# A language-model tower on one core: q's first half loaded behind stage one's second group, and one tree decision taken inside the next group's layer norm

## The chip, the cores and the metric

The kernel runs on one core of a Trainium2 chip. The metric is the device time of one execution in microseconds (us), the median of several runs. Engines are named as in the profile: PE is TensorE, PEld its weight load, DVE is VectorE, ACT is ScalarE, POOL is GpSimd, and SP is SyncE, which only issues transfers here.

## The reference, cut to what matters

```python
h = tok_weight[x] + (lora_A[x] @ lora_B) * 8 / sqrt(8)        # 16 x 256 tokens, 256 wide
# attention, 16 heads of 16
q, k, v = split(layernorm(h) @ Wattn + battn)
att = q @ k.T / 4 + einsum('bhtd,tsd->bhts', q, embk[rel])    # relative keys
att = softmax(causal(att))
y = att @ v + einsum('bhts,tsd->bhtd', att, embv[rel])        # relative values
h = h + y @ Wproj + bproj
# feed-forward: 8 trees of 255 nodes (depth 7)
logits = layernorm(h) @ W_in.T + b_in
decisions = logits > 0       # walk from the root of each tree; only nodes on the path count
out = h + (silu(logits) * on_path) @ W_out.T
```

## The kernel before

There are three stages, each over eight groups of 512 tokens (`G = 8`, `TILES = 4` tiles of 128 tokens).

Stage one embeds a group, normalises it and computes q, k and v. q and k are split by ACT and DVE into three bf16 parts and stored to the scratch tensor `qk_d` in HBM in four stores, u = 0 to 3 (`store_qkv`, line 467), v to `v_d` (line 470) and h to `h_d` (`store_h`, line 459). SP issues these in a fixed order, one group's body after the other (`body1`): the store of h for group g + 2, then the five stores of group g. DVE runs `front1(g + 2)` (h and the layer norm of the group after next, in which the third part of u = 0 is made at the hook `between`) among the splits of group g. The buffers `parts[u]` exist once for each u: ACT's `copy_qk(g, u)` (lines 671 and 674) waits on `parts_stored[u]`, that is until the store of the group before has landed.

Stage two is attention. It goes over halves of the batch (four sequences, that is two groups of stage one) and within a half over query parity (`par`): `q_stack[par]` holds the q of four sequences for one half of the positions. `start_q(half, par)` is six transfers of 256 KB (line 425), `start_k_a` six of 64 KB (line 435), `start_v` two of 512 KB (line 429). Before the change SP issues `start_q(0, 0)` and `start_k_a(0, 0)` behind the stores of group 6 and `start_q(0, 1)`, `start_v(0)` and `start_k_a(0, 1)` behind the stores of group 7, the last. Then it waits until everything of stage one has been stored and raises `stage1_done`, for which ACT waits ahead of its first write to `att_b`. PE begins stage two with `first2`: sixteen uses of `relative_keys` (line 1212, eight matmuls each) into four PSUM banks. The first waits for `q_loaded[0]`; use k from 4 on waits until use k - 4 has been copied out to `att_a`, even ones by ACT (line 739), odd ones by DVE (line 966). Then come the steps of attention: `scores` (lines 1232 and 1244), the maxima on DVE (line 954), the exponentials on ACT (line 727), the transposes (line 1254). In steps 4 to 14 the relative keys of the next pass go to `att_b`.

Stage three is the trees. For each group PE runs over p = 0 to 9: `logits(p)` (line 1398, twelve matmuls, the first six for m = 0), `combine(p - 2)` (line 1419, 24 matmuls), `reach(p)` (line 1407, two matmuls on the decisions). DVE's `decide(p)` (line 1073) makes the decisions from the logits of m = 0; ACT's `silus(p)` (line 818) and `high(p)` (line 826) follow `reach(p)`, and DVE's `low(p)` (line 1079) follows `high(p)`. At p = 3 DVE also does `front3(g + 1)`, the layer norm of the next group: statistics (lines 205, 209, 211), then a wait for the square root of ACT (`root3`, line 715, which ACT does after `high(3)`), then the reciprocal and its refinement (lines 214 to 218) and the normalised rows (line 220). In group 0 DVE and ACT also split the weights, and the tail of attention's last pass (`tail_norm`, line 984; PE's `tail_back`, line 1307) stands at p = 4 and 5.

Of the kernel before, what the change touches and what calls it, by code (L numbers as in the profile page):

```python
# [31 lines left out]
G = 8  # L32
# [8 lines left out]
PAR, DEPTH = 8, 7  # L41
# [13 lines left out]
def need(eng, sem, count):  # L55

    if not (isinstance(count, int) and count <= 0):
        eng.wait_ge(sem, count)
# [20 lines left out]
def beyond(g):  # L79

    return isinstance(g, int) and g >= G


def last(g):
    return isinstance(g, int) and g == G - 1


def first(g):
    return isinstance(g, int) and g == 0
# [21 lines left out]
def tower_kernel(nc, idx, tok_w, lora_a, lora_b, wattn, battn, vbias, wproj, bproj, embk_rev, embv_pad,  # L111
                 w_in, b_in, w_out, ident_in, tree_in, out):
    ctx = ExitStack()
    with ctx:
# [79 lines left out]
        def layer_norm(dve, call, src, st, mvt, lnt, dst, variance, std, done, chain, between=lambda: None):  # L194


            n = [call * LN_LINKS]

            def link(ins):
                n[0] = n[0] + 1  # L200
                ins.then_inc(chain, 1)
                dve.wait_ge(chain, n[0])

            for i in range(TILES):
                ins = nc.vector.bn_stats(st[:, i, :], src[:, i, :])  # L205
            link(ins)
            apart(dve, dve_waited)
            for i in range(TILES):
                ins = nc.vector.bn_aggr(mvt[:, i, :], st[:, i, :])
            link(ins)  # L210
            nc.vector.tensor_scalar(lnt[:, 0, :], mvt[:, :, 1], EPS, None, ALU.add).then_inc(variance, 1)
            between()
            dve.wait_ge(std, call + 1)
            link(nc.vector.reciprocal(lnt[:, 2, :], lnt[:, 1, :]))
            link(nc.vector.tensor_tensor(lnt[:, 3, :], lnt[:, 2, :], lnt[:, 2, :], ALU.mult))
            link(nc.vector.tensor_tensor(lnt[:, 3, :], lnt[:, 3, :], lnt[:, 0, :], ALU.mult))
            link(nc.vector.tensor_scalar(lnt[:, 3, :], lnt[:, 3, :], -0.5, 1.5, ALU.mult, ALU.add))
            link(nc.vector.tensor_tensor(lnt[:, 2, :], lnt[:, 2, :], lnt[:, 3, :], ALU.mult))
            for i in range(TILES):
                ins = nc.vector.tensor_scalar(dst[:, i, :], src[:, i, :], mvt[:, i, 0:1], lnt[:, 2, i:i + 1],  # L220
                                              ALU.subtract, ALU.mult)
            link_last = ins
            link_last.then_inc(done, 1)
# [126 lines left out]
        def tree_bank(p, m):  # L350

            return 2 + p % 2 * 2 + m
# [68 lines left out]
        def start_q(eng, half, par):  # L421
            for n, p in enumerate(Q_PARTS):
                src = qk_d[0, p, par, :, bass.ds(half * GT, GT)].rearrange("(h d) t -> d h t", d=HD)
                dst = q_stack[par][n:KS:len(Q_PARTS), :, :, :]
                eng.dma_start(dst.rearrange("d (h c) t b -> d h (c t b)", h=H), src).then_inc(q_loaded[par], 16)

        def start_v(eng, half):
            for u in range(2):
                eng.dma_start(v_in[u][:], half_rows(v_d, half, u)).then_inc(v_loaded, 16)

        def start_k_a(eng, half, slot):
            for n, p in enumerate(K_PARTS):
                src = qk_d[1, p, 0, slot * P:(slot + 1) * P, bass.ds(half * GT, GT)].rearrange("(h d) t -> d h t", d=HD)
                dst = k_stack[n:KS:len(K_PARTS), slot, :].rearrange("d (h t) -> d h t", h=H // 2)
                eng.dma_start(dst, src).then_inc(k_loaded[slot], 16)
# [11 lines left out]
        def _(sp):  # L447
# [8 lines left out]
            def store_h(g, half, par):  # L456
                sp.wait_ge(h_made, g + 1)
                apart(sp, sp_waited)
                sp.dma_start(rows(h_d, g), h_new[par][:]).then_inc(h_stored[par], 16)

            def store_qkv(g, half, par):
                for u in range(4):
                    sp.wait_ge(qk_part3, 4 * g + u + 1)
                    apart(sp, sp_waited)
                    dst = qk_d[u // 2, :, :, (u % 2) * P:(u % 2 + 1) * P, bass.ds(g * T, T)]
                    src = parts[u][:, :, :].rearrange("p n (j t) -> p (n j) t", j=2)
                    sp.dma_start(dst.rearrange("n j p t -> p (n j) t"), src).then_inc(parts_stored[u], 16)
                sp.wait_ge(v_copied, 2 * (g + 1))
                apart(sp, sp_waited)
                sp.dma_start(rows(v_d, g), v_out[par][:]).then_inc(v_stored[par], 16)  # L470

            def body1(g, half, par):
                if not beyond(g + 2):
                    store_h(g + 2, half + 1, par)
                store_qkv(g, half, par)
                if isinstance(g, int) and g == G - 2:

                    for s in parts_stored:
                        sp.wait_ge(s, 32)
                    start_q(sp, 0, 0)  # L480
                    start_k_a(sp, 0, 0)
                if last(g):
                    start_q(sp, 0, 1)
                    for s in v_stored:
                        sp.wait_ge(s, 16)
                    start_v(sp, 0)
                    start_k_a(sp, 0, 1)
# [367 lines left out]
        def _(dve):  # L855
# [89 lines left out]
            def front3(g, half, par, between=lambda: None):  # L945
                dve.wait_ge(h3_loaded[par], 16 * (half + 1))
                need(dve, x3_transposed, g)
                layer_norm(dve, g, h3[par], stats3, mv3, ln3, xn3, var3, std3, xn3_ready, chain3, between)
# [26 lines left out]
            def tail_norm(g, par, a):  # L975
                if a == 0:
                    flat = sums[par][:].rearrange("p h b -> p (h b)")
                    need(dve, h2_ready, 2 * g)
                    nc.vector.reciprocal(flat, flat).then_inc(inv_ready, 1)
                    dve.wait_ge(inv_ready, g + 1)  # L980
                dve.wait_ge(y_back, 2 * g + a + 1)
                for j in range(2):
                    b = 2 * a + j
                    ins = nc.vector.tensor_tensor(
                        yn[:, b, :].rearrange("p (h d) -> p h d", h=H),
                        ps[:, tail_bank(g), j * C:(j + 1) * C].rearrange("p (d h) -> p h d", h=H),
                        sums[par][:, :, b:b + 1].to_broadcast([P, H, HD]), ALU.mult)
                ins.then_inc(yn_ready, 1)

            def tail_proj(g, a):  # L990
                dve.wait_ge(proj_full, 2 * g + a + 1)
                nc.vector.tensor_tensor(yn[:, 2 * a:2 * a + 2, :], ps[:, tail_bank(g), :].rearrange("p (i c) -> p i c", i=2),
                                        bp[:, :].unsqueeze(1).to_broadcast([P, 2, C]), ALU.add).then_inc(proj_ready, 1)
# [75 lines left out]
            def decide(g, p):  # L1069
                dve.wait_ge(logit_full, WT * g + 2 * p + 1)  # L1070
                need(dve, reach_full, WT * g + 2 * (p - 1))
                b = small[:, 8 + 2 * p:9 + 2 * p]
                nc.vector.tensor_scalar(dec[p % 2][:], ps[:, tree_bank(p, 0), :], b, 0.0, ALU.add, ALU.is_gt).then_inc(dec_ready, 1)  # L1073
# [15 lines left out]
            def trees(g, half, par, following):  # L1089
                for p in range(PAR + 2):  # L1090
                    if first(g) and p in TAIL_BACK_AT:
                        tail_norm(G - 1, 1, TAIL_BACK_AT.index(p))
                    if first(g) and p in TAIL_PROJ_AT:
                        tail_proj(G - 1, TAIL_PROJ_AT.index(p) // 2)
                    if p < PAR:
                        decide(g, p)
                    if first(g) and p + 2 < PAR:
                        split_wi(p + 2)
                    if first(g) and p < PAR:
                        split_wo(p)  # L1100
                    if 1 <= p <= PAR:
                        low(g, p - 1)
                    if p == 3 and following:
                        front3(g + 1, half + par, 1 - par)
                    if p == (9 if first(g) else 8) and following:
                        low_x3(g + 1, 1 - par)
                finish(g, half, par)
                if following:
                    need(dve, out_stored[1 - par], 16 * (half + par))
# [393 lines left out]
```

## Time and profile before

| | |
|---|---|
| median of 3 runs | 1136.43 us (1136.36 to 1144.52) |
| the profiled execution's own time | 1137.65 us, its span 1135.8 us |
| PE busy | 1036.1 us, 91% of the span |
| DVE, ACT busy | 658.1 and 654.8 us, 58% each |
| mean granted TensorE clock | 0.977 of full speed |
| chain that ended last | PE 73%, DVE 9%, ACT 7%, issue 6%, DMA 2% |

Stage one runs to about 140 us, stage two to about 718 us, stage three to the end. Times below are us from the span's start. A row of the timeline is start, duration, engine, line, operation, what is written and read, the count, and in square brackets the idle time before it with what ended it. A row of the waits is the waiting line, what it waited for, us in total, times, longest. A row of the windows gives for a stretch the busy time of each engine, then the granted clock (1.00 is 2.4 GHz, 0.50 is 1.2 GHz), the busy share of the DMA engines and GB/s.

### The profile page before, as it was taken

To read this page: it belongs to the slowest core of one execution; us is meant where nothing else is said; L and a number is where in the kernel's file an instruction comes from. 1 tells how busy PE (TensorE), PEld (TensorE's weight loads), DVE (VectorE), ACT (ScalarE), POOL (GpSimd) and SP (SyncE) were. 2 spreads that over 40 slices of the span, in tenths; PEclk is the share of its full clock that TensorE was granted. 3 is DMA by queue.
4 is the path that set the end of the run, shared out by engine and by line. 5 is a ranking of instruction groups with operands and counts; after the bars stand their busy time and mean duration, and the time that the engine had idled before them with its cause. 6 is when DMAs were issued, how large, how long until landed. Compare 5 with 4: busy or idle time off the path is not lost.

```text
span 1135.8 us, 28707 instructions
## 1 busy us (share of the span) xinstructions
PE 1036.1 (91%) x11456; PEld 918.7 (81%) x11488; DVE 658.1 (58%) x1124; ACT 654.8 (58%) x1672; POOL 182.3 (16%) x208
## 2 busy tenths in 40 slices
PE   2999878998989989899998998999999999999998
PEld 1777677797978978789887888888888888888887
DVE  3799755676656766567765675654344534344432
ACT  1466757776676766667757666753443534343533
POOL 6765000121212212122121221201000000000000
PEclk9899969999999999999999999999999999999999
DMA  5487791635426354363552371301010110101000
GB/s 181 113 237 234 213 248 30 142 75 138 97 75 159 76 137 97 78 154 81 127 108 76 101 259 41 83 19 56 1 38 1 37 37 0 37 0 37 0 19 19
DMA packets 96224, 104.05 MB, mean 92 GB/s; under 512 B 9560, under 2 KB 88304, under 8 KB 95728
## 3 DMA queue, kind: packets, MB, share of 16 engines
q1 hardware_dynamic: 85616, 72.89, 23.1%
q0 software_dynamic: 10496, 29.58, 11.7%
q8 instruction: 81, 1.33, 0.5%
q14 instruction: 31, 0.25, 0.1%
HBM read 64.61 MB, written 37.75 MB: 90 GB/s over the span
## 4 chain that ended last, share of the span: by engine, by line
PE 73%; DVE 9%; ACT 7%; issue 6%; DMA 2%; POOL 1%; SPq 0%; DVEq 0%; ACTq 0%; POOLq 0%
PE ps L1419 15%; PE ps L1398 14%; PE ps L1291 8%; PE ps L1232 8%; PE ps L1212 7%; PE ps L1254 6%; PE ps L1271 4%; ACT probs L727 3%; PE ps L1244 3%; PE ps L1327 3%; PE ps L1407 2%; DVE xn L220 1%; PE ps L1136 1%; DVE stats L205 1%; ACT att_b L739 1%
## 5 line engine op out<-in xcount | busy, mean ns | idle before, releaser
L727 ACT ACTIVATE probs<-ps,neg_max 128x128 f32<-128x128 f32 (+1 forms) x512 | 240.0, 534 | 34.4 <-DVE neg_max L954 33.1
L818 ACT ACTIVATE acts<-ps,small 128x512 f32<-128x512 f32 x128 | 81.2, 686 | 221.1 <-remote 125.0
L954 DVE TENSOR_REDUCE neg_max<-ps 128x2 f32<-128x512 f32 (+1 forms) x192 | 133.0, 693 | 118.7 <-PE ps L1244 118.0
L1419 PE MATMUL ps<-wo_hi,m_hi 128*128 128x256 f32 x512 | 145.6, 284 | 0.0
L1419 PE MATMUL ps<-wo_lo,m_hi 128*128 128x256 f32 x512 | 144.9, 283 | 0.0
L1419 PE MATMUL ps<-wo_hi,m_lo 128*128 128x256 f32 x512 | 144.7, 283 | 0.0
L1212 PE MATMUL ps<-q_stack,r_stack 97*128 97x64 bf16 x1536 | 117.1, 234 | 24.6 <-ACT att_b L739 9.1
L1073 DVE TENSOR_SCALAR dec<-ps,small 128x512 bf16<-128x512 f32 x64 | 48.0, 750 | 138.7 <-PE ps L1398 138.6
L727 ACT ACTIVATION_READ_ACCUMULATOR probs<-ps,neg_max 128x1 f32 x512 | 127.1, 261 | 0.0
L1212 PEld LDWEIGHTS ps<-q_stack,r_stack 97*128 97x128 bf16 x1536 | 98.6, 112 | 32.6 <-ACT att_b L739 17.3
L1254 PE MATMUL ps<-ident,probs 128*128 128x128 f32 x768 | 120.2, 280 | 2.1 <-ACT probs L727 2.1
L1398 PE MATMUL ps<-x_hi,wi_hi 128*128 128x512 f32 x256 | 111.3, 435 | 0.7 <-DVE x_lo L1057 0.7
L1079 DVE TENSOR_TENSOR m_lo<-acts,m_hi 128x512 fp32r<-128x512 f32 x128 | 83.3, 693 | 31.0 <-ACT m_hi L826 31.0
L1398 PE MATMUL ps<-x_lo,wi_hi 128*128 128x512 f32 x256 | 100.8, 394 | 0.0
L1398 PE MATMUL ps<-x_hi,wi_lo 128*128 128x512 f32 x256 | 100.3, 392 | 0.0
L1419 PEld LDWEIGHTS ps<-wo_hi,m_hi 128*128 128x128 f32 x512 | 98.0, 191 | 2.0
L1419 PEld LDWEIGHTS ps<-wo_lo,m_hi 128*128 128x128 f32 x512 | 98.0, 192 | 1.9
L1419 PEld LDWEIGHTS ps<-wo_hi,m_lo 128*128 128x128 f32 x512 | 98.0, 191 | 0.0
L960 DVE COPY att_b<-ps 128x512 f32<-128x512 f32 x108 | 89.1, 825 | 10.5 <-PE ps L1254 10.5
L1232 PE MATMUL ps<-ident,att_b 128*128 128x128 f32 x512 | 88.7, 296 | 4.3 <-ACT probs L727 3.6
L1254 PEld LDWEIGHTS ps<-ident,probs 128*128 128x128 f32 x768 | 88.0, 145 | 3.7 <-ACT probs L727 2.6
L1232 PEld LDWEIGHTS ps<-ident,att_b 128*128 128x128 f32 x512 | 72.3, 206 | 18.5 <-issue 9.6
(124 smaller groups left out, 1928.3 us busy)
## 6 DMA issues: line engine op xcount, KB each, us to landing
qk_d<-parts SPq DMA_DIRECT2D x32, 384.0 KB, 3.1
q_stack<-qk_d SPq DMA_DIRECT2D x48, 256.0 KB, 5.8
k_stack<-qk_d SPq DMA_DIRECT2D x192, 64.0 KB, 2.8
k_stack<-qk_d SPq DMA_DIRECT2D x48, 128.0 KB, 6.4
h_d<-h_new SPq DMA_DIRECT2D x8, 512.0 KB, 3.5
v_d<-v_out SPq DMA_DIRECT2D x8, 512.0 KB, 5.1
v_in<-v_d SPq DMA_DIRECT2D x8, 512.0 KB, 6.1
y_d<-y1s POOLq DMA_DIRECT2D x32, 128.0 KB, 3.9
```

The source lines that it names most:

```text
L727: ins = nc.scalar.activation(pr[:, cols], sc[:, cols], ACT.Exp, bias=neg_max[:, x:x + 1], accum_out=sums[par][:, x // XB, x % XB:x % XB + 1])
L818: nc.scalar.activation(acts[p % 2][m][:], ps[:, tree_bank(p, m), :], ACT.Silu, bias=small[:, 8 + 2 * p + m:9 + 2 * p + m]).then_inc(acts_r ...
L954: nc.vector.tensor_reduce(neg_max[:, s * XP[par]:(s + 1) * XP[par]], ps[:, 2 + s % 2, :].rearrange("p (x s) -> p x s", x=XP[par]), AX.X, A ...
L960: nc.vector.tensor_copy(*columns_of(par, s)).then_inc(pt_copied[1], 1)
L1073: nc.vector.tensor_scalar(dec[p % 2][:], ps[:, tree_bank(p, 0), :], b, 0.0, ALU.add, ALU.is_gt).then_inc(dec_ready, 1)
L1079: nc.vector.tensor_tensor(m_lo[p % 2][m][:], acts[p % 2][m][:], m_hi[p % 2][m][:].bitcast(F32), ALU.subtract).then_inc(lo_ready, 1)
L1212: ins = nc.tensor.matmul(ps[:, a_bank(g, k), i * XS:(i + 1) * XS], r_stack[:, T - 1 - u:T - 1 - u + P], q_stack[par][:, :, t, :], start=Tr ...
L1232: nc.tensor.matmul(bank[:, at:at + P], att[par][:, x // 2, j, :, x % 2], ident[:], start=(i == 0 and j == 0), stop=False, is_transpose=Tru ...
L1254: ins = nc.tensor.transpose(ps[:, 4 + s % 2, n * P:(n + 1) * P], probs[s % 2][:, n * P:(n + 1) * P], ident[:])
L1291: ins = nc.tensor.matmul(ps[32 * q:32 * q + HD, y2_bank(g, c), i * XS:(i + 1) * XS], rv[:, T - 1 - u, :], att[par][:, :, j, t, :], start=( ...
L1398: ins = nc.tensor.matmul(ps[:, tree_bank(p, m), :], a[:, k, w:w + P], b[par][:, k, :], start=(n == 0), stop=False, skip_group_check=True)
L1419: ins = nc.tensor.matmul(ps[:, 6 + i // 2, (i % 2) * C:(i % 2 + 1) * C], a[p % 2][m][:, i * P:(i + 1) * P], b[:, 2 * p + m, :], start=(p = ...
```

## The change

Two edits. In SP's order, `start_q(0, 0)` moves from behind the stores of group 6 to behind those of group 1, with the wait for the eight stores of groups 0 and 1; `start_q(0, 1)` moves from behind the stores of group 7 to behind those of group 6, after `start_k_a(0, 0)`. In DVE's order, `decide(g, 4)` moves from the head of p = 4 into the hook `between` of the layer norm of group g + 1, after line 211 and ahead of the wait for the square root, for each g that has a next group (0 to 6).

```diff
-                if isinstance(g, int) and g == G - 2:
+                if isinstance(g, int) and g == 1:
 
                     for s in parts_stored:
                         sp.wait_ge(s, 32)
                     start_q(sp, 0, 0)
+                if isinstance(g, int) and g == G - 2:
                     start_k_a(sp, 0, 0)
+                    start_q(sp, 0, 1)
                 if last(g):
-                    start_q(sp, 0, 1)
                     for s in v_stored:
                         sp.wait_ge(s, 16)
                     start_v(sp, 0)
...
-                    if p < PAR:
+                    if p < PAR and not (p == 4 and following):
                         decide(g, p)
...
                     if p == 3 and following:
-                        front3(g + 1, half + par, 1 - par)
+                        front3(g + 1, half + par, 1 - par, lambda: decide(g, 4))
```

## Rows read from the trace of the kernel before

**Rows 1.** The page, part 2: granted TensorE clock in 40 slices, in tenths
```profile
PEclk9899969999999999999999999999999999999999
```

**Rows 2.** Timeline of PE, from stage one into stage two
```profile
146.96 7.57 PE L1212 MATMUL ps<-q_stack,r_stack 97*128 97x64 bf16 x128 [6.85 <-DMA q_stack<-qk_d]
155.41 1.10 PE L1232 MATMUL ps<-ident,att_a 128*128 128x128 f32 x4 [0.88 <-DVE att_a L966]
...
166.25 0.69 PE L1232 MATMUL ps<-ident,att_a 128*128 128x128 f32 x4
```

**Rows 3.** Timelines of ACT and DVE in the same stretch
```profile
141.44 0.63 ACT L679 ACTIVATE parts<-rest 128x512 bf16<-128x512 f32 x1 [0.24 <-DVE rest L892]
...
165.72 1.34 ACT L739 ACTIVATE att_b<-ps 128x512 f32<-128x512 f32 x2
...
141.92 1.28 DVE L896 TENSOR_TENSOR parts<-rest,parts 128x512 bf16<-128x512 f32 x2
```

**Rows 4.** Timeline of SP's queue in the same stretch
```profile
135.13 5.21 SPq L425 DMA_DIRECT2D q_stack<-qk_d  x6
...
144.34 5.82 SPq L467 DMA_DIRECT2D qk_d<-parts  x4
...
151.26 4.79 SPq L425 DMA_DIRECT2D q_stack<-qk_d  x6
...
157.38 5.17 SPq L435 DMA_DIRECT2D k_stack<-qk_d  x6
```

**Rows 5.** Windows of 2 us: PE, PEld, DVE, ACT, POOL busy, clock, DMA, GB/s
```profile
150.00:152.00 2.00, 2.00 (x39) 2.00 (x37) 1.53 (x3) 1.26 (x3) 0.00 (x0) 0.50 1.15 345
...
166.00:168.00 2.00, 2.00 (x30) 1.98 (x28) 1.38 (x2) 1.88 (x9) 0.00 (x0) 1.00 1.12 214
```

**Rows 6.** Timeline of SP's queue in stage one, groups 1 and 2
```profile
73.58 0.39 SPq L459 DMA_DIRECT2D h_d<-h_new  x1
76.33 7.22 SPq L467 DMA_DIRECT2D qk_d<-parts  x4
```

**Rows 7.** qk_d stores to landing: two issued 68.7 to 69.3, two at 144.3 and 145.0
```profile
DMA to landing us min/median/max: 3.4/3.7/4.1
...
DMA to landing us min/median/max: 6.7/6.9/7.1
```

**Rows 8.** Timelines of ACT and DVE, start of group 3's splits
```profile
83.00 0.71 ACT L671 ACTIVATE x<-ps,small 128x512 f32<-128x512 f32 x1
...
84.53 0.69 DVE L892 TENSOR_TENSOR rest<-x,parts 128x512 f32<-128x512 f32 x1 [0.55 <-ACT parts L671]
```

**Rows 9.** Windows, one group of stage one (columns as in rows 5)
```profile
72.00:86.00 14.00, 12.51 (x70) 10.18 (x70) 13.05 (x33) 9.32 (x16) 9.47 (x9) 1.00 0.77 226
```

**Rows 10.** Waits of PE, 775 to 1130 us, groups 1 to 7 of stage three
```profile
PE ps L1407 <- DVE dec L1073: 8.3, 6, 1.4
```

**Rows 11.** Timelines of DVE and PE in group 1, p = 3 and 4
```profile
795.61 0.17 DVE L211 TENSOR_SCALAR ln<-mv 128x4 f32<-128x4 f32 x1
800.11 0.18 DVE L214 RECIPROCAL ln<-ln 128x4 f32<-128x4 f32 x1 [4.33 <-ACT ln L715]
...
802.42 0.75 DVE L1073 TENSOR_SCALAR dec<-ps,small 128x512 bf16<-128x512 f32 x1
...
797.42 0.39 PE L1398 MATMUL ps<-x_lo,wi_hi 128*128 128x512 f32 x1
...
803.45 0.38 PE L1407 MATMUL ps<-dec,tree 128*128 128x512 bf16 x1 [1.38 <-DVE dec L1073]
```

**Rows 12.** Timelines of DVE and PE in group 0, p = 3 to 5
```profile
740.70 0.18 DVE L214 RECIPROCAL ln<-ln 128x4 f32<-128x4 f32 x1 [1.49 <-ACT ln L715]
...
743.59 0.76 DVE L984 TENSOR_TENSOR yn<-ps,sums 128x256 f32<-128x256 f32 x2
...
745.29 0.40 PE L1407 MATMUL ps<-dec,tree 128*128 128x512 bf16 x1 [2.19 <-DVE dec L1073]
```

**Rows 13.** Windows around the same place (columns as in rows 5)
```profile
745.50:748.90 3.40, 3.40 (x11) 2.82 (x10) 2.58 (x6) 3.33 (x6) 0.80 (x1) 0.50 0.18 12
```

## The prediction

> **What bounds the kernel now.** I read the page first. Its clock line is at 9 or 10 tenths in all slices but the sixth, near 150 us, which has 6 [rows 1]; so one place is odd, and it is where stage one ends. The timeline of PE shows why: the first matmul of stage two, at 146.96, has 6.85 us of idle time before it, ended by the load of q [rows 2]. PE's last matmul of stage one was thus at 140.11. ACT and DVE also end stage one soon, at 141.44 + 0.63 = 142.07 and 141.92 + 1.28 = 143.20 [rows 3]. SP's queue shows the load issued only from 135.13 on, over 5.21 us [rows 4]: a whole half of q arrives when everybody waits for it. The windows show the clock at 0.50 (1.2 GHz) while PE is already busy all the time, and back at 1.00 (2.4 GHz) by 166 [rows 5]. Stage one itself is bound by DVE, 13.05 of 14.00 us busy, with the DMA engines at 0.77 [rows 9]. In stage three PE is the bound; its waits name one line only, the decisions: 8.3 us in six waits of 1.4 [rows 10]. The timelines of DVE and PE show the place [rows 11]: DVE has its variance at 795.78, then waits 4.33 us for ACT's square root, works through the rest of the layer norm and decides tree 4 only at 802.42; PE waits 1.38 us for that.
>
> **The decision, groups 1 to 6.** Nothing is added or taken away, one instruction of 0.75 us is moved ahead of the wait. Its logits (m = 0) are ready when the sixth matmul, begun at 797.42, ends at 797.81; the decision is then done at about 798.7, before the square root comes at 800.1 [rows 11]. It lies in the 4.33 us in which DVE does nothing, and that is its cover; without cover it would put 0.75 us on the rest of the layer norm, whose result PE wants only at p = 8. PE then goes straight on to `reach(4)`. Behind the decision on DVE stand the rest of the norm and `low(3)`, which comes 0.7 us earlier than now. What could be late next is `combine(3)`, which wants `low(3)` but has the twelve matmuls of `logits(5)` ahead of it, and ACT, which has to load a table again between the square root and `silus(4)`: from 800.1 to 802.1, where `reach(4)` would begin (803.45 - 1.38). So the whole wait goes: 6 x 1.38 = **8.3 us** [rows 10, 11]. Bounds: 8.3 above; below 4, if the other engines' instructions absorb half.
>
> **The decision, group 0.** Here DVE waits only 1.49 us for the square root [rows 12], enough for 0.75 us. PE waits 2.19 us for the decision, so `reach(4)` could begin at about 743.1. But the next thing on PE is the second `tail_back`, which needs the `yn` that DVE finishes at 743.59 + 0.76 = 744.35; PE goes on at about 744.45 where now it does at 745.29 + 0.21 = 745.50: **1.0 us**. The clock is at 0.50 right after this gap, for 3.40 us of fully busy PE [rows 13], work that takes 1.70 us at 1.00. Gaps of 1.38 us leave no such mark in groups 1 to 6 [rows 1, 11], and what remains here is 0.9 us; so I add **1.7 us**, with 0 as the lower bound.
>
> **q's first half, at the boundary.** The wait of 6.85 us goes, but not all is gained. Uses 0 to 3 of the relative keys run from 140.2. Use 4 waits for ACT's copy of use 0: ACT is free at 142.07, a copy and its signal take up to 0.88 us (PE's idle time behind the last one, [rows 2]), so 142.8. Use 5 waits for DVE's copy of use 1: 143.20 + 0.75 = 143.95. From there the pace is that of now, 7.57 / 16 = 0.473 us a use, so eleven uses end at 149.15, and `scores` begin 0.88 us later, at 150.0, not 155.41: **5.4 us**. The bounds: 6.85 if ACT and DVE cost nothing, 4.4 if each copy takes half a microsecond more. The new last wait is DVE's splits of group 7.
>
> **The clock there.** The five steps from 155.41 to 166.25 take 10.84 us at 0.50 [rows 2, 5]. Four transposes take 1.10 us there and 0.69 at 1.00; were PE alone the bound, five steps would take 10.84 x 0.69 / 1.10 = 6.8 us, 4.0 less. DVE's maxima and ACT's exponentials stand between the steps and don't follow that clock, so the gain lies between 0 and 4.0; I take the middle, **2.0 us**. It is had only if the clock stays up. For it: the largest gap left is 0.8 us. Against it: at 150 to 152 PE is busy for 2.00 of 2.00 us with relative keys, and the clock stays at 0.50 [rows 5]; such work doesn't bring it up, and might not hold it.
>
> **The loads that change places.** `start_q(0, 1)` behind group 6 costs nothing: between 135.13 and 144.34 SP issues twelve loads either way, so the stores of group 7 leave at 144.34 as now, and its data is wanted only at step 4, some 15 us after issue. `start_v` and `start_k_a(0, 1)` move up by 4.79 us, so the last k load is issued at about 157.8 and not at 162.55 [rows 4]; `stage1_done` follows it. ACT waits for that before `att_b`, 165.72 now, 158.3 then: 0.5 us to spare, and 0.5 to 1 us lost if the stores land late; the covering work is the softmax of steps 0 to 3.
>
> **q's first half, in stage one.** This is what the change pays. SP waits for the last store of group 1, issued at 69.3 and landed 4.1 us later [rows 7], 73.4. Then it issues six loads in 5.21 us [rows 4], to 78.6. Behind them stand the store of h, at 73.58 now and 78.6 then, and the first store of group 2, at 76.33 now [rows 6] and 79.0 then. The other three stores of group 2 leave spread over the 7.22 us from 76.33 on, and SP has caught up by the second; POOL's gathers have their own queue, and are wanted two groups later. But the transfers themselves lie in the way: the first load issued at 135.13 to the last landing at 146.9 make 11.7 us [rows 2, 4], and stores issued behind these loads landed after 6.9 us, not 3.7 [rows 7]. So the first store of group 2 lands at 79.0 + 6.9 = 85.9. ACT needs it for group 3 at 83.00 and would be 2.9 us late; DVE, which sets the pace, has 0.55 us of idle time before the split that follows [rows 8]: **2.4 us lost**. The lower bound is 0 (a landing after 3.5 us, 82.5, is in time). For the upper I let the lateness return once in the next group: the share of idle DMA time is 0.23 x 14 = 3.2 us a group [rows 9], the loads bring over 6 us, so 3 us are left over; 2.4 + 3.0 = 5.4.
> The Trainium skill has a rule that speaks against this edit: on DMA: Bandwidth & Descriptors, § Queues, rings and completion order, each DMA engine takes the descriptors of one issuing engine's ring in order, so a store issued behind six loads waits for their data; and by § Issuing engines are not separate DMA queues, POOL's gathers share the same 16 engines. The longer landings in the trace agree with it. By this rule strictly, store behind the whole of q, the loss is the 2.4 us above; by the landing of an undisturbed store it is 0.
>
> **The sum.** 8.3 + 1.0 + 1.7 + 5.4 + 2.0 - 2.4 = 16.0 us. The profiled execution's own time is 1137.65 us, so 1121.65; it lies 1.22 us above the median of the runs, 1136.43, and for that median the sum gives **1120.4 us**.
>
> **Rivals.**
> (a) The clock falls at the boundary anyway, since relative keys don't hold it: 2.0 us less, 1122.4. The 0.50 at 150 to 152 under a busy PE speaks for it, the short gaps against it. 20%.
> (b) The load is paid in stage one in full: its traffic, in a stage with the DMA engines at 0.77, delays stores in two groups, 5.4 us, the upper bound above, and the clock at the boundary stays down. Then 5.4 gained is 5.4 lost, and only the decision's 11.0 us remain: 1125.4. The doubled landing times of [rows 7] speak for it, the quiet clock of stage one against it. 15%.
> (c) The decision gains nothing, because DVE held at `between` or ACT's table load is what lasts next: then 5.0 us remain, 1131.4. The 4.33 us of idle DVE speak against it. 5%.
> (d) Slower: behind the loads a backlog stays, and each of groups 3 to 7 finds its first store not landed. Each costs 3.2 us more than the last landing allowed (6.9 for 3.7), 5 x 3.2 + 2.9 = 18.9, against 16.4 gained elsewhere if the clock stays down at the boundary: 1136.4 - 16.4 + 18.9 = 1138.9. It decides from 16.4 us lost in stage one on. The 3.2 us of idle DMA time a group speak against it, since they clear 6 us in two groups. 3%.
>
> **How the numbers follow.** My forecast with the clock up has 55%, (a) 20, (b) 15, (c) 5, (d) 3, and 2 for what I don't see. The range reaches below to no loss in stage one and 2.0 us more from the clock: 1120.4 - 2.4 - 2.0 = 1116. Above it takes in (b) and the bounds of group 0: 1125.4 + 1.7 = 1127. A difference within 1%, 11.4 us, is about what a measurement of this kernel can't tell from none. Faster by over 1% means below 1125.1: the forecast and (a) nearly whole, and a seventh of (b), 0.77. Within 1%: 0.21, and slower 0.02, as (d) is within 1% in most of its forms.
>
> **What would show it.** In the profile after: PE's waits for `dec` gone in groups 1 to 6, with DVE's idle time before line 214 down from 4.33 to about 1.5 after the decision; the granted clock at 1.00 from 743 on. At the boundary no wait for q, two short ones for ACT and DVE, `scores` 7 to 8 us after the last matmul of stage one less its own idle time, and no half-clock stretch. In stage one one wait of ACT in group 3 near 83 us, 2 to 3 us long, and the end of stage one 2.4 us later. The prediction is wrong if that wait repeats, if the clock falls at either place, or if PE finds another wait at p = 4.

## The result, and the profile after

The changed kernel takes 1126.88 us in the median of four runs (1125.14 to 1127.72). The kernel before, on the same chip, takes 1140.09 us (1136.36 to 1144.52). The ratio is 0.9881, with a 95% interval from 0.9831 to 0.9930: 1.2% faster. The forecast was 1120.4 us, its range 1116 to 1127. The kernel before is not so sharp as its first three runs looked: over all later runs, three batches with medians from 1138.7 to 1140.2, it lies between 1133.7 and 1145.0 us.

The profiled execution of the changed kernel has a span of 1123.3 us, 12.5 less than before. Lines of code from 480 on have moved down by one, so L1213 is the old L1212. First the page (parts 1, 2 and 4):

```profile
PE 1038.1 (92%) x11456; PEld 919.9 (82%) x11488; DVE 655.5 (58%) x1124; ACT 653.6 (58%) x1672; POOL 183.2 (16%) x208
...
PEclk9899979999999999999999998999999999999999
...
PE 77%; DVE 8%; ACT 6%; issue 4%; DMA 3%; POOL 1%; SPq 0%; DVEq 0%; ACTq 0%; POOLq 0%
```

The sixth slice of the clock is at 7 where it was at 6 [rows 1]: the boundary between the stages still has a slow stretch. DMA on the chain that ended last went from 2% to 3%, though the wait for q is no longer on it: another wait for a transfer is.

The timeline of PE at the boundary, which answers to [rows 2]:

```profile
145.81 2.01 PE L1213 MATMUL ps<-q_stack,r_stack 97*128 97x64 bf16 x32
148.59 0.61 PE L1213 MATMUL ps<-q_stack,r_stack 97*128 97x64 bf16 x8 [0.77 <-ACT att_a L740]
149.80 5.26 PE L1213 MATMUL ps<-q_stack,r_stack 97*128 97x64 bf16 x88 [0.60 <-DVE att_a L967]
155.94 1.10 PE L1233 MATMUL ps<-ident,att_a 128*128 128x128 f32 x4 [0.88 <-DVE att_a L967]
...
166.77 0.69 PE L1233 MATMUL ps<-ident,att_a 128*128 128x128 f32 x4
```

The wait of 6.85 us for q is gone. In its place stand the two short waits that the prediction names, for the copies of ACT and DVE. From the first relative keys to the first scores it takes 155.94 - 145.81 = 10.13 us, where from PE's last work of stage one to the first scores it took 155.41 - 140.11 = 15.30. But the scores begin no earlier than before, since stage one ended later. And the five steps that follow take 166.77 - 155.94 = 10.83 us in this profile, as they did (10.84). The windows there, which answer to [rows 5], say why (us, then busy time of PE, PEld, DVE, ACT and POOL, the clock, the DMA share, GB/s):

```profile
148.00:150.00 2.00, 0.82 (x12) 0.68 (x13) 2.00 (x4) 1.62 (x3) 0.00 (x0) 1.00 1.03 266
150.00:152.00 2.00, 2.00 (x39) 2.00 (x37) 1.55 (x3) 0.74 (x2) 0.00 (x0) 0.97 1.14 217
152.00:154.00 2.00, 2.00 (x38) 2.00 (x36) 1.47 (x3) 1.33 (x3) 0.00 (x0) 0.50 1.13 218
...
166.00:168.00 2.00, 2.00 (x30) 1.98 (x29) 1.30 (x3) 1.87 (x8) 0.00 (x0) 1.00 0.90 180
```

The clock falls to 0.50 all the same, near 152, while PE is fully busy with relative keys; in the kernel before it had fallen during the wait for q (0.69 over 144 to 146).

How long the slow stretch lasts behind the first scores differs between profiles of the same code. In a second profile of the changed kernel (e9 below) the clock is back at 1.00 earlier:

```profile
155.24 1.10 PE L1233 MATMUL ps<-ident,att_a 128*128 128x128 f32 x4 [0.88 <-DVE att_a L967]
...
163.15 0.74 PE L1233 MATMUL ps<-ident,att_a 128*128 128x128 f32 x4
165.31 0.69 PE L1233 MATMUL ps<-ident,att_a 128*128 128x128 f32 x4
```

The five steps take 165.31 - 155.24 = 10.07 us there. Over the ten profiles in which q is loaded early and no extra matmuls stand in the way, they take 10.07 to 10.84 us, and every one of them has the fall.

In stage one, SP's queue (answering to [rows 6]), and the landing of the store issued at 80.1 (answering to [rows 7]):

```profile
74.71 4.12 SPq L425 DMA_DIRECT2D q_stack<-qk_d  x6
...
80.07 7.87 SPq L467 DMA_DIRECT2D qk_d<-parts  x4
...
L467 SPq DMA_DIRECT2D qk_d<-parts x1: 384/384/384, 80.1 to 80.1; - x1
DMA to landing us min/median/max: 8.6/8.6/8.6
```

The first store of group 2, which in the kernel before landed after 3.5 us, takes 8.6 and lands at 88.7. The timelines of ACT and DVE (answering to [rows 8]) show who waits:

```profile
88.72 0.71 ACT L672 ACTIVATE x<-ps,small 128x512 f32<-128x512 f32 x1 [4.02 <-DMA qk_d<-parts]
...
90.25 0.69 DVE L893 TENSOR_TENSOR rest<-x,parts 128x512 f32<-128x512 f32 x1 [4.67 <-ACT parts L672]
```

ACT waits 4.02 us for that store and DVE 4.67 where it had 0.55: 4.1 us are lost, once. In stage one's length it is 4.2 us (the table below).

In stage three, group 1, the timeline of DVE answers to [rows 11]:

```profile
790.91 0.17 DVE L211 TENSOR_SCALAR ln<-mv 128x4 f32<-128x4 f32 x1
793.15 0.75 DVE L1074 TENSOR_SCALAR dec<-ps,small 128x512 bf16<-128x512 f32 x1 [2.07 <-PE ps L1399]
795.40 0.18 DVE L214 RECIPROCAL ln<-ln 128x4 f32<-128x4 f32 x1 [1.51 <-ACT ln L716]
```

The decision is taken in what was idle time, and 1.51 us of it remain, as forecast. PE's waits for `dec` have disappeared from the whole trace. In group 0 PE waits 0.8 us for `yn`, and the clock stays up; the waits of PE from 715 to 775 us, and the windows there (answering to [rows 13]):

```profile
PE ps L1308 <- DVE yn L985: 0.8, 1, 0.8
...
741.00:744.00 3.00, 2.08 (x11) 1.48 (x12) 2.97 (x7) 2.65 (x5) 0.34 (x1) 1.00 0.00 0
744.00:747.00 3.00, 3.00 (x20) 2.69 (x19) 3.00 (x7) 0.70 (x2) 0.45 (x1) 1.00 0.51 160
```

To compare whole executions I cut each span at four places that can be read from the timelines: SP's first store of the parts, the end of PE's work in stage one (the first relative key, or in the kernels that wait for q that time less the wait), the first scores, and DVE's first `x_lo` of stage three. The table has the lengths in us, of every kernel profiled.

| kernel | start | stage one | boundary | stage two | stage three |
|---|---|---|---|---|---|
| before | 48.8 | 91.3 | 15.3 | 560.6 | 419.8 |
| changed | 50.4 | 95.5 | 10.1 | 557.8 | 409.5 |
| e1 decision only | 48.8 | 91.3 | 15.2 | 562.2 | 409.6 |
| e2 loads only | 47.9 | 95.4 | 10.1 | 566.6 | 418.4 |
| e3 one load a group | 47.7 | 90.5 | 10.1 | 560.9 | 409.6 |
| e4 six behind group 5 | 47.9 | 95.8 | 10.1 | 563.1 | 409.4 |
| e5 six from POOL | 47.7 | 91.2 | 10.1 | 564.1 | 409.5 |
| e6 gaps filled | 48.9 | 91.1 | 10.7 | 571.4 | 409.5 |
| e7 all filled | 48.7 | 91.2 | 15.6 | 557.9 | 409.3 |
| e8 three and three | 48.6 | 91.3 | 10.1 | 560.6 | 409.5 |
| e9 changed, again | 48.6 | 96.5 | 10.1 | 557.0 | 409.6 |
| e10 as e3, again | 47.8 | 91.4 | 10.1 | 563.6 | 409.6 |
| e11 as e8, again | 47.8 | 93.4 | 10.1 | 559.5 | 409.5 |
| e12 twelve loads | 47.6 | 103.6 | 10.1 | 559.9 | 409.6 |

The columns of the boundary and of stage three repeat to a tenth or two for the same arrangement. Stage one does so less well: two profiles of one form differ by 1.0 us (changed and e9), 0.9 (e3 and e10) and 2.1 (e8 and e11). Stage two runs the same code in all of them and scatters between 557 and 571 us. For the changed kernel the differences add up to its profile's gain: 1.5 later at the start, 4.2 lost in stage one, 5.2 gained at the boundary, 2.7 of scatter in stage two, 10.3 gained in stage three, 12.5 in all.

### The profile page after: what moved, and what is told of

Same layout as the page of the kernel before. It is cut to its first block, busy times and chain, and to the rows that moved or that the text cites. A ratio compares the mean times of both kernels' runs of the same rounds, so it can differ in the third digit from the quotient of the medians.

```text
span 1123.3 us, 28707 instructions
## 1 busy us (share of the span) xinstructions
PE 1038.1 (92%) x11456; PEld 919.9 (82%) x11488; DVE 655.5 (58%) x1124; ACT 653.6 (58%) x1672; POOL 183.2 (16%) x208
## 4 chain that ended last, share of the span: by engine, by line
PE 77%; DVE 8%; ACT 6%; issue 4%; DMA 3%; POOL 1%; SPq 0%; DVEq 0%; ACTq 0%; POOLq 0%
PE ps L1420 16%; PE ps L1399 15%; PE ps L1292 8%; PE ps L1233 8%; PE ps L1213 7%; PE ps L1255 6%; PE ps L1272 4%; PE ps L1245 3%; ACT probs L728 3%; PE ps L1328 3%; PE ps L1408 2%; PE ps L1137 1%; DMA qk_d<-parts 1%; DVE rest L893 1%; DVE neg_max L955 1%
## 5 line engine op out<-in xcount | busy, mean ns | idle before, releaser
L1213 PE MATMUL ps<-q_stack,r_stack 97*128 97x64 bf16 x1536 | 117.4, 234 | 18.3 <-DVE att_b L967 8.6
L1213 PEld LDWEIGHTS ps<-q_stack,r_stack 97*128 97x128 bf16 x1536 | 98.9, 112 | 26.3 <-ACT att_b L740 16.3
L961 DVE COPY att_b<-ps 128x512 f32<-128x512 f32 x108 | 89.2, 826 | 10.7 <-PE ps L1255 10.7
```

The lines of the kernel that those rows point to most:

```text
L961: nc.vector.tensor_copy(*columns_of(par, s)).then_inc(pt_copied[1], 1)
L1213: ins = nc.tensor.matmul(ps[:, a_bank(g, k), i * XS:(i + 1) * XS], r_stack[:, T - 1 - u:T - 1 - u + P], q_stack[par][:, :, t, :], start=Tr ...
```

## The experiments

**Each edit alone.** The first run is the kernel before with the second edit of the diff only, the second with the first edit only.

> The kernel before with the second edit alone: decide(g, 4) in the hook of the layer norm, the loads of q where they were. Theory: the two edits don't touch each other, and this one is worth what stage three got shorter by in the changed kernel, 10.3 us from the first x_lo to the end (2.5 in group 0, 1.3 in each of groups 1 to 6). So the time is 10.3 us below the kernel before. Rival: part of the 10.3 us came from the earlier loads (another state of the clock or of the queues in stage three); then it is clearly less, 5 us or so. Boundary and stage one as before: PE waits 6.8 us for q, the clock falls there.

> The kernel before with the first edit alone: the loads moved, the decision where it was. Theory: 5.1 us gained between PE's last matmul of stage one and the first scores, 4.1 us lost in stage one where ACT waits for the first store of group 2; net 1.0 us faster, which is nearly nothing. Rival one: the profile of the changed kernel showed stage two 2.7 us shorter, and if that is an effect of the loads, the net is 3.7 us. Rival two: stage one's stall differs from run to run with the gathers, and the net is between 2 us slower and 3 us faster. The trace should show one wait of ACT of 3 to 5 us near 84 us in each case.

The decision alone: 1129.32 us, ratio 0.9896 (0.9857 to 0.9936), and 10.2 us less in stage three, nothing in stage one and at the boundary. The loads alone: 1142.36 against 1140.20 us, ratio 1.0013 (0.9984 to 1.0042), no difference. Its profile has both halves of the bargain, 4.1 us lost in stage one and 5.2 gained at the boundary. So, as far as the intervals can tell, all of the measured gain is the decision's. One thing in the second run was not looked for. It still has PE's wait of 2.19 us in group 0, before which the clock stood at 1.00 and after which it fell in the kernel before [rows 12, 13]. Here are PE's timeline and the windows in that run:

```profile
749.43 0.38 PE L1408 MATMUL ps<-dec,tree 128*128 128x512 bf16 x1 [2.19 <-DVE dec L1074]
...
748.00:750.00 2.00, 0.57 (x6) 0.61 (x7) 2.00 (x5) 0.37 (x1) 0.00 (x0) 1.00 0.00 0
750.00:752.00 2.00, 2.00 (x12) 1.67 (x11) 2.00 (x5) 2.00 (x5) 0.79 (x1) 1.00 0.00 0
```

The same gap, and the clock stays at 1.00. So 418.4 us, not 419.8, is what stage three takes without the decision's move when the clock doesn't fall. The move is worth 8.9 us there, and 1.4 more where the clock falls (one profile of this kind, and one of the other).

**Where the loads stand in stage one.** Both runs are the changed kernel with SP's loop written out, so that any group can be named.

```diff
-                if isinstance(g, int) and g == 1:
+                if g == 1:
                     for s in parts_stored:
                         sp.wait_ge(s, 32)
-                    start_q(sp, 0, 0)
+                start_q(sp, 0, 0, {1: (0,), 2: (1,), 3: (2,), 4: (3,), 5: (4, 5)}.get(g, ()))
```

In the second all six loads go out at `g == 5`.

> The changed kernel, but the six loads of q's first half go out one behind each of groups 1 to 4 and two behind group 5 (SP's loop written out). The same bytes in stage one. Theory (a burst of six loads in the one ring delays the store behind it): one load of 256 KB delays the next store by under 1 us, less than the 3.7 us that lie between a landing and ACT's need of it, so ACT's wait goes and the time is 4 us below the changed kernel, 15 below the kernel before. Rival (the DMA engines have not enough idle time in stage one, whatever the order): the stall is only spread, the stage is 3 to 4 us longer than in the kernel before, and the time equals the changed kernel's.

> The changed kernel, but all six loads go out behind group 5 in place of group 1 (SP's loop written out), when POOL's gathers are over. Theory of the ring: the burst still stands ahead of group 6's first store, so ACT waits in group 7 for 2 to 4 us, and the time is 0 to 2 us below the changed kernel. Rival (the gathers' traffic on the same DMA engines is what makes the burst costly): without it the loads drain sooner and the wait is under 1 us, the time 3 to 4 us below the changed kernel.

One load a group: 1123.10 us, ratio 0.9841 (0.9794 to 0.9889). Stage one takes 90.5 us (91.4 in its second profile), no longer than in the kernel before. The first store behind a single load lands after 5.2 us where it took 3.5, more than the microsecond expected, and ACT can still do without it. Six behind group 5: 1129.38 us, ratio 0.9901 (0.9862 to 0.9940), stage one 95.8. ACT's waits in the one and in the other, each the only one on a transfer:

```profile
ACT x L675 <- DMA qk_d<-parts: 0.8, 1, 0.8
```

```profile
ACT x L673 <- DMA qk_d<-parts: 5.2, 1, 5.2
```

And the landing of the store behind the six loads in the second:

```profile
DMA to landing us min/median/max: 7.0/7.0/7.0
```

So the stage has room for the bytes, only not in one burst ahead of a store. POOL's gathers are not needed for the wait: behind group 5 they are over, and the wait is there. But they are not cleared of a part of it. The store lands after 7.0 us there and after 8.6 behind group 1. The wait is longer all the same, since the store leaves 3.5 us later than it did without the burst (2.2 behind group 1; the different starts taken off), and in the kernel before it landed only 1.7 us before ACT wanted it (3.2 for the store of group 2). No run separates the gathers from the place.

**Another queue.** The changed kernel, the six loads issued by POOL behind its own work for stage two, with a semaphore of their own.

```diff
-                    start_q(sp, 0, 0)
...
             for n, part in enumerate(K_PARTS):
                 pool.dma_start(r_stack[n:KS:len(K_PARTS), 0:T], ekp[:, part, :]).then_inc(ek_stacked, 16)
+            for s in parts_stored:
+                pool.wait_ge(s, 32)
+            start_q(pool, 0, 0, q_first)
```

> The changed kernel, but the six loads of q's first half are issued by POOL, behind its gathers and its small loads for stage two (at about 105 to 115 us), and not by SP. The same bytes go over the same DMA engines in a burst, but no store of SP stands behind them in SP's queue. Theory (the burst is costly since the store stands behind it in the same queue): ACT's wait for a store is under 1 us, stage one from the first store of the parts to PE's last matmul takes 91 us as in the kernel before (95.4 in the changed kernel, 95.7 with the burst behind group 5), and the time is 4 us below the changed kernel. Rival (traffic alone delays the stores): a wait of 3 to 5 us as in the two other bursts.

1127.72 us, ratio 0.9909 (0.9874 to 0.9944). No wait of ACT for a store, stage one 91.2 us: as the theory said. The 4 us below the changed kernel don't show in the time: its ratio is no lower than the changed kernel's, in another batch. And the theory's reason doesn't hold. Here is POOL's burst, SP's stores around it, and the landing of two of them, issued at 109.2 and at 116.1:

```profile
107.76 3.38 POOL L426 DMA_DIRECT2D q_stack<-qk_d  x6
...
102.41 7.19 SPq L468 DMA_DIRECT2D qk_d<-parts  x4
...
116.07 8.04 SPq L468 DMA_DIRECT2D qk_d<-parts  x4
...
L468 SPq DMA_DIRECT2D qk_d<-parts x1: 372/372/372, 109.2 to 109.2; - x1
DMA to landing us min/median/max: 8.4/8.4/8.4
...
L468 SPq DMA_DIRECT2D qk_d<-parts x1: 372/372/372, 116.1 to 116.1; - x1
DMA to landing us min/median/max: 6.0/6.0/6.0
```

The store issued 1.4 us after POOL's burst began lands after 8.4 us, as late as the one behind SP's own burst (8.6), though nothing of q stands in its queue and POOL was still issuing. It is the last of its group, and ACT wants it much later. The first of the next group leaves 8.3 us after the burst's start and still takes 6.0 us. By these two landings, what saved this kernel is where the burst fell between two groups, not whose queue it was in; a burst of POOL's right ahead of a group's first store was not run. The Trainium skill, on the page DMA: Bandwidth & Descriptors, § Issuing engines are not separate DMA queues, says that transfers started by different engines run on the same 16 DMA engines and interleave there. The trace agrees, with the 8.4 us. These runs cannot tell a share for the order within one queue.

**How long a burst may be.** Three loads behind group 1 and three behind group 3; and, on the changed kernel, `start_q(sp, 0, 1)` moved up as well, twelve behind group 1.

> The changed kernel with three of the six loads behind group 1 and three behind group 3 (SP's loop written out). Theory of the queue: each load of 256 KB puts the landing of the next store off by 1.2 us or so. Six gave a wait of 4.0 us with 3.7 us of slack used up, so three put it off by about 3.9 us, and ACT waits 0 to 0.7 us in groups 3 and 5. Rival (SP's own wait for the landing of group 1's stores is most of the cost): the wait in group 3 is over 2 us, and that in group 5, without SP's wait, is nothing.

> The changed kernel with both halves of q, twelve loads, behind group 1. Theory (the store behind the loads lands when they have drained): three loads gave no wait and six one of 4.0 us; six more of 256 KB at the rate of the first six, 0.9 to 1.2 us each, make ACT's one wait in group 3 about 9.5 to 11 us long, and the boundary between the stages stays as it is with six. Rival (past some length of the burst other engines are caught too, POOL's gathers first): further waits in groups 4 and 5, of DVE for gathered rows or of ACT for stores, 3 us or more in sum.

Three and three: 1122.04 us in its one run, no wait on a transfer, stage one 91.3 us. Twelve: 1132.48 us, one run too, stage one 103.6. ACT's wait there, from its timeline, and the landing of the first store behind the twelve:

```profile
94.08 0.71 ACT L672 ACTIVATE x<-ps,small 128x512 f32<-128x512 f32 x1 [12.48 <-DMA qk_d<-parts]
...
L467 SPq DMA_DIRECT2D qk_d<-parts x1: 1982/1982/1982, 81.5 to 81.5; - x1
DMA to landing us min/median/max: 12.6/12.6/12.6
```

One wait, in one place, also with twelve; the rival's further waits are not there. From six loads to twelve it grows from 4.0 to 12.5 us, 1.4 us a load, more than the 0.9 to 1.2 expected. Three loads cost little or nothing because the first store has 3 to 4 us to spare: it landed 3.2 us before ACT wanted it in the kernel before, and in the second profile of this form it lands after 7.7 us and ACT waits 0.8. The cost has a threshold, and rises only behind it.

**The clock at the boundary.** Extra matmuls of 256 columns (fp32) on weights that are in place, their result unused, on top of the one-load-a-group form; three ahead of use 4 and two ahead of use 5, and in the second run also one ahead of each use from 6 on.

```diff
             def first2():
                 for k in range(16):
+                    for n in range({4: 3, 5: 2}.get(k, 0)):        # the second: {4: 3, 5: 2}.get(k, k > 5)
+                        nc.tensor.matmul(ps[:, 4, 0:C], ident[:], wp[:, 0, :], start=True, stop=True)
                     relative_keys(0, 0, 0, k)
```

> The spread loads, with five extra matmuls of 256 columns (fp32) in the two gaps that PE has among the first relative keys (three ahead of use 4, two ahead of use 5); their result is not used. Theory (the relative keys themselves don't hold the clock): it falls to 0.50 near 145 us all the same, and the five first steps of attention take 10 to 11 us. Rival (the two gaps, 1.4 us, let it fall): it stays at 1.00, and the five steps take about 8.5 us.

> As the run before, and one more such matmul ahead of each use from 6 on, ten of them. Theory: with dense matmuls among the relative keys the clock stays at 1.00; the ten cost 1 to 2.5 us of PE, and the five first steps of attention take about 8.5 us in place of 10.8, which prices the clock there at 2 us or a little more. Rival: ACT and DVE set the pace of these steps, and they take over 10 us at 1.00 too.

They ran once each: 1133.38 and 1124.58 us. Their stage two differs by 13.5 us (571.4 and 557.9), so these times say nothing of the clock at the boundary. The windows of the first, then of the second (busy time of PE, the clock, DMA share, GB/s):

```profile
146.00:148.00 2.00, 2.00 (x38) 1.00 1.09 243
148.00:150.00 2.00, 1.82 (x32) 0.59 1.12 255
150.00:152.00 2.00, 1.31 (x8) 0.50 1.14 341
```

```profile
152.00:154.00 2.00, 2.00 (x23) 1.00 1.00 304
156.00:158.00 2.00, 1.15 (x14) 1.00 1.05 342
158.00:160.00 2.00, 1.29 (x8) 0.62 1.11 336
```

With the gaps filled PE is busy without a break from stage one to the last relative key, and the clock still falls, at about 148.4: it is not the gaps alone. With a dense matmul ahead of each use it stays at 1.00 through all the keys, and then falls in the first softmax steps, where PE waits for ACT. The timeline of PE in that run gives the price:

```profile
155.45 0.71 PE L1236 MATMUL ps<-ident,att_a 128*128 128x128 f32 x4 [0.88 <-DVE att_a L970]
156.22 0.70 PE L1236 MATMUL ps<-ident,att_a 128*128 128x128 f32 x4
158.71 1.13 PE L1236 MATMUL ps<-ident,att_a 128*128 128x128 f32 x4 [1.56 <-ACT probs L731]
...
164.94 0.69 PE L1236 MATMUL ps<-ident,att_a 128*128 128x128 f32 x4
```

The five steps take 164.94 - 155.45 = 9.5 us, against 10.3 in the run before it (150.69 to 161.01) and 10.07 in the shortest of the forms without extra matmuls, 0.6 us less than that. The ten matmuls that bought this cost 15.6 - 10.7 = 4.9 us. What five steps would take wholly at 1.00 was not measured and stays open. The first two steps start 3.3 us before the third (155.45 to 158.71) at 1.00, and 3.8 us at 0.50 (155.94 to 159.78, from the changed kernel's timeline), and PE waits 1.56 us for ACT's `probs` in the one and 1.04 in the other. From this I take it that ACT and DVE hold most of that time.

**The forms side by side.** The changed kernel and the two spread forms, unaltered, in five rounds on one chip.

> The changed kernel unaltered, measured again beside the two spread forms. Theory: stage one's stall of 4 us is in it each time, so it lies 4 us above both spread forms and 11 to 13 us below the kernel before. Rival: the stall is an accident of one profile, and the three are equal.

> The six loads of q's first half one by one behind groups 1 to 5, unaltered from its first run. Theory: 4 us below the changed kernel, since no store of stage one is late by more than a microsecond. Rival: equal to it.

> Three loads behind group 1 and three behind group 3, unaltered from its first run, in whose profile ACT had no wait for a store. Theory: equal to the one-by-one form within 1 us, 4 us below the changed kernel. Rival: the two bursts of three cost 1 to 2 us each and it lies between.

| | median us | ratio to before | interval |
|---|---|---|---|
| before | 1139.82 | 1 | |
| changed | 1128.84 | 0.9904 | 0.9870 to 0.9937 |
| one load a group | 1124.88 | 0.9852 | 0.9815 to 0.9888 |
| three and three | 1124.48 | 0.9869 | 0.9834 to 0.9903 |

The spread forms are 4.0 and 4.4 us below the changed kernel in the medians, what the stall costs, though the intervals of the ratios still overlap. The stall came back in the changed kernel's profile, 4.5 us this time:

```profile
ACT x L672 <- DMA qk_d<-parts: 4.5, 1, 4.5
```

Three and three had a wait of 0.8 us in this profile and a stage one of 93.4 us, 2 us longer than in its first; it stands on the edge. One load a group is the form to keep, by its profiles: in both, no wait of ACT for a store is above 0.8 us. It is clearly faster than the kernel before; that it is faster than the changed one rests on the medians and on the missing stall, with intervals that overlap.

## Why the prediction was right, and where its terms were off

The time is inside the range, 0.12 us from its upper end: two of the four runs lie above 1127, and the same kernel took 1128.84 in the later batch. That it fell inside is in part luck. The prediction's own list of signs says that it is wrong if the clock falls at either place, and at the boundary it fell. Five terms of six have the sign of the forecast and came within 2 us of their size; the sixth, the clock at the boundary, gave nothing of its 2.0 in one profile and 0.8 in the other. The errors nearly all went one way, too good.

- **The decision, groups 1 to 6: 8.3 us.** Measured 7.8: the length of a group went down by 50.75 - 49.45 = 1.30 us (the first `x_lo` of two groups in DVE's timeline: 926.64 - 875.89 before, 868.57 - 819.12 after), not 1.38. The whole step held, cover included: the wait for the root still has 1.51 us of idle time in it.
- **The decision, group 0: 1.0 and 1.7 us.** Measured 2.5 together (61.97 us to 59.48, from the first `x_lo` to the first result). The 1.0 is `yn`, as reckoned: against the loads-only run, in which the clock didn't fall, the move gains 8.9 us in the stage, 1.1 more than groups 1 to 6. The clock's 1.7 was 1.4 in this pair of profiles, and the loads-only run shows that the same gap doesn't always bring the clock down. It should have been a chance, not a sum.
- **q at the boundary: 5.4 us.** Measured 15.30 - 10.13 = 5.2, in all runs that have the edit (e6 and e7 with their extra matmuls aside). The two waits for ACT's and DVE's copies are where the step put them, of 0.77 and 0.60 us.
- **The clock there: 2.0 us. This step failed.** It took the gaps as the cause of the fall and weighed the relative keys only as a doubt, rival (a). Measured: nothing in the first profile, 10.83 us for the five steps against 10.84, and 0.8 us in the second, 10.07; the clock fell in both. In the run with the gaps filled it fell in the midst of relative keys, with PE busy all the time, and in the run with everything filled it fell in the softmax steps. The row that told it was among [rows 5]: PE 2.00 of 2.00 us busy, clock 0.50.
- **q in stage one: 2.4 us lost.** Right in mechanism and place, too small: 4.1 us, and by the length of stage one 4.1 to 5.2 in the three profiles that have six loads behind group 1. Two parts of the term were off. The store landed after 8.6 us, not 6.9: [rows 7] gave the landing of stores with q and k loads ahead of them, of which half were small k loads. And the 0.55 us before DVE's split was taken as room. It is the time from ACT's result to DVE, and it is there again after the stall.
- **The loads that change places: nothing.** Right; no run shows a wait for q's second half, v or k at the boundary.
- **The rivals.** (a) came true. (b) did in substance, though with one wait and not with delays in two groups: the loads alone are worth nothing that a measurement shows (1.0013), since 4.1 lost meets 5.2 gained. The prediction gave it 15%, and put it at 1125.4. (c) and (d) did not happen; the burst has one wait, even at twelve loads.

Put together, 7.8 + 2.5 + 5.2 + 0 - 4.1 = 11.4 us, against 16.0 in the forecast. That accounts for 4.6 of the 6.5 us between 1120.4 and 1126.88. The base accounts for more than the rest: the forecast stood on 1136.43, a median of three runs, and the fourth run brought it to 1140.09, 3.7 higher. The other way, the medians differ by 13.2 us and not by 11.4; 1.8 us have no term, less than stage two scatters.

## What to carry to other kernels

A decision or a small result that PE waits for can be slipped into a wait that its engine already has, if the numbers for it are ready by then; that is worth the whole of PE's wait, each time round. A load moved forward out of a wait is not free because the engines' mean share is under one: look for the store or load that is issued next and for the slack of whoever needs it, and split the burst so that each piece is shorter than that slack. Where a clock gain is part of a sum, ask first whether the work that will stand in the gap is of a kind during which the same trace shows the clock high.

## What the runs showed of the hardware that was not expected

- A stage of the same code scatters. Stage two took 557.0 to 571.4 us over fourteen profiles with no relation to the edits that I can see. Most of it goes with the clock. Here are the windows over the whole of stage two, of the changed kernel and of the longest (e6), with PE's busy time, the clock, the DMA share and GB/s:

```profile
155.94:713.78 557.84, 519.94 (x8248) 0.97 0.45 112
```

```profile
150.69:722.12 571.43, 529.38 (x8248) 0.94 0.45 109
```

  The same number of matmuls keeps PE busy 9.4 us longer at the lower mean clock, out of 13.6 us in all. In the other profiles it is alike: the five with 0.97 take 557.0 to 560.6 us, the six with 0.96 559.5 to 564.1, the two with 0.95 563.6 and 566.6. Whole runs show it too: of ten runs of the loads-only kernel the shortest, 1135.49 us, has a mean clock of 0.976, the longest, 1146.72, one of 0.960. Why the clock stays low for longer in one execution than in another was not found. The waits of PE from 160 to 715 us, in the kernel before and in the changed one, also have gaps that no engine explains:

```profile
PE ps L1291 <- issue: 6.7, 2, 3.8
PE ps L1244 <- issue: 2.2, 1, 2.2
```

```profile
PE ps L1292 <- issue: 3.3, 2, 2.4
PE ps L1245 <- issue: 2.5, 1, 2.5
```

  They differ by 3.1 us in these two. What makes them was not tried.
- The clock did not follow PE's busy time at the boundary. It fell to 0.50 in the middle of 97-row, 64-column matmuls that ran without a gap (at about 148.4 us in the run with the gaps filled), and stayed at 1.00 through the same keys in the run that puts a 256-column fp32 matmul ahead of each use.
- A burst of 1.5 MB from one engine's queue delayed a store of another's as much as one of its own: 8.4 us to landing for SP's store issued 1.4 us into POOL's loads, 8.6 behind SP's own, 3.4 to 4.1 for the two of [rows 7] without a burst. Each of the first two is one store.
